# Expert jobs of 128 tokens instead of 256, tokens stationary in the up products, and the token gather moved one job further ahead

## The diff under test

A job is now 128 pairs (`CAP` = 128, one block). In the up products the *tokens* are stationary and 512 columns of a whole matrix move, so the hidden values come out with tokens on partitions (`hid_rows`) and are transposed on PE (`transpose_hidden`) before they are split. `atg`, `xg` and `y_sb` have one buffer each. PE runs the down products of job g - 1 in the body of job g, behind the up products of job g and the transposes of job g + 1; the last job's stand in a new `finish` behind the loop, where the job count is read a second time. The semaphores of the pieces are split into `up_hi`/`up_lo` (pieces 0 to 3) and `w2_hi`/`w2_lo` (4 and 5). SP loads pieces 0 to 3 of job g + 1 ahead of pieces 4 and 5 of job g. POOL gathers for job g + 2 ahead of the scatter of job g - 1. `places` compares against four multiples of 128 instead of two of 256, and the lists have 20 blocks instead of 26. The new bodies, by engine (what they replace is printed above):

```diff
-CAP = 256
+CAP = 128
-NB = (JOBS + 1) * BL
+NB = (JOBS + 2) * BL
...
         def jobs(eng, start, body, finish):
...
+            finish(eng.value_load(jobs_i[0:1, 1:2], min_val=JOBS_MIN - 1, max_val=JOBS - 1))
...
             def load_pieces(g, qs):
...
                 for q in qs:
+                    if q >= 4:
+                        if not first(g):
+                            sp.wait_ge(w2_lo, 2 * g + q - 3)
+                    elif not first(g):
+                        sp.wait_ge(up_lo, 4 * g + q + 1)
...
                     load_piece(e, q, q)
+
+            def load_job(g):
+                load_pieces(g + 1, range(4))
+                load_pieces(g, (4, 5))
...
+            def scatter_rows(g):
+                if not first(g):
+                    pool.wait_ge(landed, 16 * g)
+                pool.tensor_copy(scatter_i[:, :], lst[:, bass.ds(g, 1), 1]).then_inc(scatter_i_ready, 1)
+                pool.wait_ge(scatter_i_ready, g + 1)
+                pool.wait_ge(down_used, 2 * g + 12)
+                pool.sem_inc(pool_turn, 1)
+                pool.indirect_dma_start(
+                    out=y_rows, out_offset=bass.IndirectOffsetOnAxis(ap=scatter_i[:, 0:1], axis=0),
+                    in_=y_sb[:, :], in_offset=None).then_inc(landed, 16)
...
+            def body(g):
+                pool.wait_ge(tg_full, g + 2)
+                gather_tokens(g + 2)
                 if not first(g):
+                    scatter_rows(g - 1)
...
+            def tokens_hi(g):
+                act.wait_ge(tg_full, g + 1)
+                act.copy(atg[:, 0, :, :], tg_psum()).then_inc(tg_hi, 1)
+
+            def hidden_hi(g):
+                act.wait_ge(ht_full, g + 1)
+                act.wait_ge(down_full, 2 * g + 10)
+                act.copy(hid_t[:, 0, :, :], ps[:, HT_BANK, :].rearrange("p (j n) -> p j n", j=IC)).then_inc(hid_hi, 1)
...
+            def body(g):
+                if not first(g):
+                    hidden_hi(g - 1)
                 act.wait_ge(w1_used, g + 1)
                 split_hi(g + 1, (0, 1))
+                act.wait_ge(up_full, g + IC + 1)
+                act.wait_ge(hid_f, g + IC)
+                act.activation(silu[:, 0, 0:INTER], ps[:, 0, :], ACT.Silu).then_inc(silu_done, 1)
+                tokens_hi(g + 1)
                 split_hi(g + 1, (2, 3))
+                act.wait_ge(down_full, 2 * g + 10)
+                split_hi(g, (4, 5))
...
+            def weighted(g):
+                if not first(g):
+                    dve.wait_ge(landed, 16 * g)
+                w = lst[:, bass.ds(g, 1), 2].bitcast(F32)
+                for h in range(2):
+                    dve.wait_ge(down_full, 2 * g + h + 11)
+                    dve.tensor_scalar(y_sb[:, h * HALF:(h + 1) * HALF], ps[:, DOWN_BANKS[h], 0:HALF], w, None, ALU.mult).then_inc(down_used, 1)
...
+            def body(g):
+                if not first(g):
+                    hidden_lo(g - 1)
+                split_lo(g + 1, (0, 1))
+                dve.wait_ge(silu_done, g + IC + 1)
+                if not first(g):
+                    dve.wait_ge(ht_full, g)
+                dve.tensor_tensor(hid_rows[:, :], silu[:, 0, 0:INTER], ps[:, 1, :], ALU.mult).then_inc(hid_f, 1)
+                tokens_lo(g + 1)
+                split_lo(g + 1, (2, 3))
+                if not first(g):
+                    weighted(g - 1)
+                split_lo(g, (4, 5))
...
+            def up(m):
+                for k in range(KC):
+                    last = mm3(ps[:, m, :], lambda s: atg[:, s, k, :], lambda s: w13[m][s][:, k, :], k == 0, k == KC - 1)
+                return last
+
+            def transpose_hidden(g):
+                pe.wait_ge(hid_f, g + IC + 1)
+                for j in range(IC):
+                    last = pe.transpose(ps[:, HT_BANK, j * 128:(j + 1) * 128], hid_rows[:, j * 128:(j + 1) * 128], ident[:, :])
+                last.then_inc(ht_full, 1)
+
+            def down(g):
+                pe.wait_ge(w2_lo, 2 * g + 4)
+                pe.wait_ge(hid_lo, g + IC + 1)
+                pe.wait_ge(down_used, 2 * g + 10)
+                for h in range(2):
+                    for k in range(IC):
+                        last = mm3(ps[:, DOWN_BANKS[h], 0:HALF], lambda s: hid_t[:, s, k, :],
+                                   lambda s: w2v[s][:, k, h * HALF:(h + 1) * HALF], k == 0, k == IC - 1)
+                    last.then_inc(down_full, 1)
...
+            def body(g):
+                pe.wait_ge(up_lo, 4 * g + 6)
+                pe.wait_ge(tg_lo, g + 1)
+                pe.wait_ge(hid_f, g + IC)
+                up(0).then_inc(w1_used, 1)
+                if not first(g):
+                    transpose_hidden(g - 1)
+                pe.wait_ge(up_lo, 4 * g + 8)
+                up(1).then_inc(up_full, 1)
+                transpose_tokens(g + 1)
+                if not first(g):
+                    down(g - 1)
+
+            def finish(last):
+                transpose_hidden(last)
+                down(last)
```

More of the change, by code:

```diff
@@ L277, in build @@
         gather_i_ready, scatter_i_ready = sem("gather_i_ready"), sem("scatter_i_ready")
-        xg_loaded = [sem(f"xg_loaded{i}") for i in range(BL)]
+        xg_loaded, ht_full = sem("xg_loaded"), sem("ht_full")
         tg_full, tg_hi, tg_lo, w1_used = sem("tg_full"), sem("tg_hi"), sem("tg_lo"), sem("w1_used")
@@ L517, in _ @@
                 with sp.If(count > g):
-                    load_pieces(g, range(6))
-            load_pieces(count, range(4))
-            sp.wait_ge(landed, 16 * BL * count)
+                    load_job(g)
+            sp.wait_ge(landed, 16 * count)
             for t in range(T):
@@ L607, in start @@
                 gather_tokens(0)
-            def body(g, parity):
-                pool.wait_ge(tg_full, BL * g + BL)
-                gather_tokens(g + 1)
-                if not first(g):
[L614 to L626, removed]
+                pool.wait_ge(tg_full, 1)
+                gather_tokens(1)
+            def body(g):
+                pool.wait_ge(tg_full, g + 2)
+                gather_tokens(g + 2)
+                if not first(g):
+                    scatter_rows(g - 1)
+            def finish(last):
+                scatter_rows(last)
+                pool.wait_ge(xg_loaded, 16 * last + 48)
+            jobs(pool, start, body, finish)
         @block.scalar
@@ L834, in start, with finish @@
                 split_hi(0, range(4))
[L835 to L839, removed]
+                tokens_hi(0)
+            def body(g):
+                if not first(g):
+                    hidden_hi(g - 1)
                 act.wait_ge(w1_used, g + 1)
                 split_hi(g + 1, (0, 1))
[L842 to L849, removed]
-                split_hi(g + 1, (2, 3))
-            jobs(act, start, body)
+                act.wait_ge(up_full, g + IC + 1)
+                act.wait_ge(hid_f, g + IC)
+                act.activation(silu[:, 0, 0:INTER], ps[:, 0, :], ACT.Silu).then_inc(silu_done, 1)
+                tokens_hi(g + 1)
+                split_hi(g + 1, (2, 3))
+                act.wait_ge(down_full, 2 * g + 10)
+                split_hi(g, (4, 5))
+            def finish(last):
+                hidden_hi(last)
+            jobs(act, start, body, finish)
         @block.vector
@@ L1333, in _, with tokens_lo @@
                                   ps[0:P, down_bank(u), 0:HALF], ALU.add).then_inc(down_used, 1)
[L1336 to L1341, removed]
+            def tokens_lo(g):
+                dve.wait_ge(tg_hi, g + 1)
+                dve.tensor_tensor(atg[:, 1, :, :], tg_psum(), atg[:, 0, :, :].bitcast(F32), ALU.subtract).then_inc(tg_lo, 1)
@@ L1343, in start @@
             def start():
-                tokens_lo(0, 0)
-            def body(g, parity):
-                split_lo(g, (4, 5))
+                tokens_lo(0)
+            def body(g):
+                if not first(g):
+                    hidden_lo(g - 1)
                 split_lo(g + 1, (0, 1))
[L1349 to L1356, removed]
+                dve.wait_ge(silu_done, g + IC + 1)
[3 more added lines that the diff above has]
+                tokens_lo(g + 1)
@@ L1370, in _, with finish @@
+                split_lo(g, (4, 5))
+            def finish(last):
+                hidden_lo(last)
+                weighted(last)
+            jobs(dve, start, body, finish)
             for t in range(T):
@@ L1624, in transpose_tokens @@
             def transpose_tokens(g):
[L1625 to L1629, removed]
+                pe.wait_ge(xg_loaded, 16 * g + 16)
+                if not first(g):
+                    pe.wait_ge(tg_lo, g)
+                for k in range(KC):
+                    last = pe.transpose(tg_psum()[:, k, :], xg[:, k * 128:(k + 1) * 128], ident[:, :])
+                last.then_inc(tg_full, 1)
+            def up(m):
+                for k in range(KC):
+                    last = mm3(ps[:, m, :], lambda s: atg[:, s, k, :], lambda s: w13[m][s][:, k, :], k == 0, k == KC - 1)
```

(1 more changed line is left out.)

110 lines of the change are left out of this document (44 added, 66 removed).

## What the kernel has to compute

```python
def h_of(x2, w1, w3): return silu(x2 @ w1.T) * (x2 @ w3.T)      # INTER = 512
y = sum over e of cw[t, e] * (h_of(x2, w1[e], w3[e]) @ w2[e].T)   # 8 experts, 2 per token
z = h_of(x2, sw1, sw3) @ sw2.T                                    # shared expert, all tokens
x = x + y + z
```

## Baseline

| | |
|---|---|
| median of 3 runs | 1522.69 us (1518.67 to 1528.34) |
| the profiled execution | 1518.79 us, span 1517.0 us, mean granted clock 0.846 |
| busy over the span: PE, DVE, ACT, POOL | 1089.7 (72%), 931.7 (61%), 537.5 (35%), 584.5 us (39%) |
| DMA | 270.51 MB, mean 178 GB/s |
| chain that ended last, by engine | POOL 32%, PE 25%, DVE 14%, issue 13%, DMA 12% |
| weight pieces in the expert stages | 64 issues of 768 KB (35 `eraw`, 29 `raw`) |
| gathers and scatters of the jobs | 20 and 18 |

### Its profile

One profiled execution on the slowest core, in us unless ns is written; L12 is line 12 of the kernel. 1 busy time (PEld: TensorE's weight loads), 2 busy tenths in 40 slices (PEclk: granted clock), 3 DMA queues, 4 the chain that ended last, 5 costly groups with the idle time before them and its releaser, 6 DMA issues.

```text
span 1517.0 us, 17192 instructions
## 1 busy us (share of the span) xinstructions
PE 1089.7 (72%) x6361; PEld 942.8 (62%) x6361; DVE 931.7 (61%) x1695; ACT 537.5 (35%) x754; POOL 584.5 (39%) x578
## 2 busy tenths in 40 slices
PE   6965555555525677989999995008769999999991
PEld 5953333333315677977778774008559999999991
DVE  6548777777749875535444445453786556556564
ACT  3314343333316774104443342011333234444440
POOL 0037777777740000027777777760000001211210
PEclk9978777867767778999999995558977999999996
DMA  9756666666657311367777676644111256756745
GB/s 337 297 183 196 199 195 199 198 195 199 197 160 190 88 63 42 117 205 231 218 219 219 188 240 208 191 130 93 63 61 53 105 229 221 239 207 205 238 139 173
DMA packets 81360, 270.51 MB, mean 178 GB/s; under 512 B 15618, under 2 KB 37416, under 8 KB 80661
## 3 DMA queue, kind: packets, MB, share of 16 engines
q0 software_dynamic: 35296, 148.26, 32.4%
q1 hardware_dynamic: 42502, 107.11, 22.9%
q10 hardware_dynamic: 3488, 14.16, 2.4%
HBM read 236.29 MB, written 33.19 MB: 178 GB/s over the span
## 4 chain that ended last, share of the span: by engine, by line
POOL 32%; PE 25%; DVE 14%; issue 13%; DMA 12%; ACT 3%; SPq 0%; POOLq 0%; DVEq 0%; ACTq 0%
POOL dense_logits L569 12%; POOL ring_s L558 10%; POOL ring_d L564 9%; PE ps L1382 7%; PE ps L1384 7%; PE ps L1383 7%; DMA xg<-xf_rows,gather_i 3%; DMA ring_d<-table_dst,dst_i 3%; DMA y_rows<-y,scatter_i 3%; DVE mxv L1065 3%; DVE stats L868 1%; PE ps L1473 1%; DVE de L1075 1%; DMA dl_b<-dense_logits 1%; PE ps L1628 1%
## 5 line engine op out<-in xcount | busy, mean ns | idle before, releaser
L978 DVE TENSOR_TENSOR ring_s<-ring_s,ring_d 128x776 f32<-128x776 f32 (+1 forms) x168 | 162.0, 965 | 269.7 <-DMA ring_d<-table_dst,dst_i 269.6
L558 POOL DMA_INDIRECT ring_s<-table_src,src_i x168 | 167.7, 998 | 373.4 <-DVE fd_stage L907 311.8
L1438 PE MATMUL ps<-hot_s,hot_d 128*125 128x512 f16 (+1 forms) x840 | 179.3, 377 | 164.4 <-DVE hot_s L985 164.3
L1438 PEld LDWEIGHTS ps<-hot_s,hot_d 128*125 128x125 f16 x840 | 112.9, 174 | 231.0 <-DVE hot_s L985 174.6
L569 POOL DMA_INDIRECT dense_logits<-logits,cell_i x168 | 205.5, 1223 | 51.4 <-issue 50.9
L564 POOL DMA_INDIRECT ring_d<-table_dst,dst_i x168 | 163.8, 975 | 51.2 <-issue 51.2
L679 ACT ACTIVATE hot_d<-iota_h,dst_bias 128x626 f16<-128x626 f16 x84 | 68.6, 816 | 222.0 <-PE ps L1438 217.6
L1382 PE MATMUL ps<-atg,we 128*128 128x256 f32 x432 | 122.1, 283 | 2.2 <-DVE atg L1340 2.2
L1383 PE MATMUL ps<-atg,we 128*128 128x256 f32 x432 | 121.1, 280 | 0.0
L1384 PE MATMUL ps<-atg,we 128*128 128x256 f32 x432 | 121.1, 280 | 0.0
L1382 PE MATMUL ps<-wp,at 128*125 128x384 f32 x300 | 104.6, 349 | 7.7 <-DVE at L891 4.1
(11 more groups left out here) (240 smaller groups left out, 2623.2 us busy)
## 6 DMA issues: line engine op xcount, KB each, us to landing
eraw<-in_moe_w_dram SPq DMA_DIRECT2D x35, 768.0 KB, 6.4
raw<-in_moe_w_dram SPq DMA_DIRECT2D x29, 768.0 KB, 6.2
dense_logits<-neg ACTq DMA_DIRECT2D x1, 12288.0 KB, 41.3
mix_w<-in_qkv_wT_dram SPq DMA_DIRECT2D x18, 384.0 KB, 6.3
dl_a<-dense_logits SPq DMA_DIRECT2D x2, 2187.5 KB
dl_b<-dense_logits SPq DMA_DIRECT2D x2, 2187.5 KB
y_in<-y_rows SPq DMA_DIRECT2D x5, 672.0 KB
ring_s<-table_src,src_i POOLq DMA_INDIRECT x168, 4.1
```

The source lines that it names most:

```text
L558: pool.indirect_dma_start(out=ring_s[:, j, 0:WL[l]], out_offset=None, in_=table_src[l], in_offset=bass.IndirectOffsetOnAxis(ap=src_i[:, t: ...
L978: dve.tensor_tensor(ring_s[:, j, 0:WL[l]], ring_s[:, j, 0:WL[l]], ring_d[:, j, 0:WL[l]], ALU.add).then_inc(z_ready[l], 1)
L1438: last = pe.matmul(ps[0:P, b, o:o + s1 - s0], hot_d[:, j, c * P:(c + 1) * P], hot_s[:, j, s0:s1], start=start and (n <= 5 or n == 9), stop ...
```

## Expected

PE bounded the expert jobs before; after, DMA 14.4, DVE 14.1 and PE 13.7 stood almost level. With 0.6 for waits, thirteen 15.0 us periods plus start and end gained 37.3 us: 1485 us, range 1468 to 1508.

## On the chip

The kernel now needs 4.1% less time.

The changed kernel takes 1461.97 us (median of 4 runs, 1459.95 to 1466.49) where the kernel before, run beside it, takes 1523.43: a ratio of 0.959, 95% interval 0.955 to 0.964. The forecast was 1485 with a range down to 1468.

The account below looks back on a forecast made before the run.

Parts of the forecast that it names:

- I take 14.4: DMA in the expert jobs: 5.50 MB a job at the 383 GB/s measured after the shared expert, 14.4 us a job.
- 338: DMA rate in GB/s if full, from 294 at share 0.87 where a scatter and two gathers lie: 16.3 us a job.
- The rule that I weighed: DMA: the skill's share of HBM, about 358 GB/s a core, would give 15.4 us a job; a reason to look slow.
- The allowance of 0.6 a job: Expert jobs: 0.6 us (0 to 1.5) added for waits among DMA, DVE and PE, making the period 15.0 us.
- The walk through one job: Order of work on all engines within one job: closes on 14 to 15 us, with about 4 us cover for weights.
- The start: First job: 2.5 us (0 to 4) charged because six pieces and a gather are issued at once, filling the queue.
- The end: After the last up products: splits, hidden low, down 4.2, result 0.6, scatter 3.6, leaving the loop 1.6; 22 us.
- Rival E: Expert jobs: the gather still stalls PE, as before by 1.2 us a job; 1501 us, chance 0.04.
- A: Expert jobs: queues hide everything, as at 423 GB/s, and DVE sets 14.0 us a job; 1472 us, chance 0.15.
- B: Expert jobs: DMA sets the pace at 338 to 360 GB/s, 15.8 to 16.8 us a job; 1496 to 1508, chance 0.17.
- C: Ring of raw weight slots: landings of 13.6 us make a round of 18.3 us a job; 1528 us, chance 0.07.
- D: PE's waits drop its clock: near 1500 us at 0.85, slower than the kernel before at 0.7; chance 0.05.

Follow-up runs that it names:

- experiment 1: Changed kernel with DVE's low split of w2 cut to 256 of 1536 columns and later loads of pieces 4 and 5 to 96: 1465.45 us, period 13.66.
- experiment 2: Changed kernel without the up products' third term, low split of w2 cut to 256 of 1536 columns, DMA whole: 1457.47 us, 12.95 us a job over six periods.
- experiment 3: Changed kernel without the up products' third term, pieces 4 and 5 loading 96 of 1536 columns from job 1, DVE whole: 1457.40 us, period 13.13.
- experiment 4: Changed kernel with POOL's scatter of job g - 1 put back ahead of the gather for job g + 2: 1546.79 us, 1.016 of the kernel before.
- experiment 6: Kernel before with CAP = 128 alone, weights stationary, old order of gather and scatter: 1626.43 us, 1.071 of the kernel before.

## Afterwards

### Why the prediction was right and wrong

**PE, right, and closer than its terms.** 13.7 us a job forecast, 13.66 measured, and experiment 1 shows that it alone sets the period. That the sum is met to 0.04 is in part luck. In the job from 1317.33 to 1330.99 the up products take 8.49 us (8.2 forecast), the down products 4.25 (4.2) and the ten transposes 0.92 (1.3). The 0.128 for a transpose came from twelve that ran right behind a wait; in a job without one, 1241.81 to 1243.04, they took 0.103 each.

**DMA, the first step that failed.** "I take 14.4: its mix of nine or ten pieces to two indirect transfers is nearest to the new one" was mis-sized: 12.95 to 13.1 us (experiment 2). The 383 GB/s is a mean of unlike parts: 310 in the first 4 us (share 0.89), 409 and 333 in the next two stretches of 4 us, then 423 over 9 us; what lowered the 333, at share 0.99, the trace doesn't tell. And 338, the rate divided by the share in a stretch that wasn't full, is no capacity: the same division makes 344 of experiment 1 (296 GB/s at share 0.86), and the changed kernel carries 402 without being bound by its queues. Of the three rows the largest was the one that tells what the queues can do: 423 forecast 13.0 us. "Indirect transfers always lowered the rate" did not hold: with a gather and a scatter in each job experiment 2 carries 425. The rule that I weighed pulled the same way, and it was the wrong one. The 358 GB/s of the Trainium skill (DMA: Bandwidth & Descriptors, Specifications) is, by the skill's HBM Reference (Specifications (TRN2)), a core's share when both cores of a pair stream; for a core that streams alone the same section gives about 425, and the runs agree with that: 402 GB/s over 177 us, 425 over 78 when nothing else bound the job. This kernel runs on one core, so that is the figure that should have stood beside the row of 423.

**DVE, mis-sized.** 14.1 forecast, 13.13 measured (experiment 3). The sum took mean durations, 1.755 for a split, though splits that stand back to back start closer together. DVE's timeline of the changed kernel:

```profile
1334.06 1.76 DVE L1220 TENSOR_TENSOR we<-eraw,we 128x1536 fp32r<-128x1536 f32 x1 [0.17 <-ACT we L814]
1335.73 1.75 DVE L1220 TENSOR_TENSOR we<-raw,we 128x1536 fp32r<-128x1536 f32 x1
1337.40 1.14 DVE L1375 TENSOR_SCALAR y_sb<-ps,lst 128x384 f32<-128x384 f32 x2
```

1334.06 to 1335.73 is 1.67 for an instruction listed with 1.76, and 1335.73 to 1337.40 is 1.67 for one listed with 1.75. The row for PE was read by starts in the same prediction, DVE's was not.

**The allowance of 0.6 a job, wrong.** It was taken because three engines seemed level. They stand at 13.66, 13.13 and 12.95, so the longest hides the other two. The walk through one job found 4 us of cover for the pieces and no late wait on PE; in that it was right, and the added 0.6 contradicted it. Putting the DMA term right would not have mended the sum by itself: DVE's 14.1 and the allowance still stood above PE. With them the period was 15.0 for 13.66: 13 x 1.34 = 17.4 us of the 21 by which the last scatter came early.

**The start, wrong.** 2.5 us were charged for the full queue at the first job. From the first transposes to those of job 1 it took 11.28 us, 11.2 forecast without the charge, and the period behind it was 13.2, shorter than the rest, so the charge should have been 0 or a little less: some 3 us. The stage also began 0.65 us earlier (1224.55). That makes the 21 us; the other 2.5 between 1485 and 1462 are 0.7 outside the stage, and a median that lies 2.0 us over its profiled execution where 3.8 were forecast.

**The end, right in sum.** 22 us forecast; 1412.95 to 1435.06 is 22.1. The end of the chain that ended last:

```profile
1423.75 0.70 DVE hid_t L1366
...
1430.58 0.63 DVE y_sb L1375
1431.25 0.54 issue
1432.02 3.04 DMA y_rows<-y_sb,scatter_i
```

Hidden low is done at 1424.45, 11.5 us after the last second up product (12.0 forecast); down took 6.1 us where 4.2 were forecast, at a granted clock of 0.50 from 1424.6 to 1427.8 us, behind a wait of 6.07 us, and of 1.00 after that; and the 1.6 for leaving the loop wasn't needed.

**The gather, right.** It lands before its tokens are wanted, and PE doesn't wait; experiment 4 gives the price of the old order, 85 us. Rival E had put a gather that still stalls PE at 16 us, a stall as long as before; behind a scatter in half-length jobs it isn't a fixed stall but a loop.

**The rivals.** A, "the queues hide everything", is what happened, with one change: it had DVE setting 14.0 us, and PE sets 13.66. It came out at 1472 with the charge for the start in it, and so outside what was needed. B and C didn't come: landings in `raw` took 11.7 us at worst in the first jobs and 8.0 after them. D didn't come either (clock 0.99), but experiments 4 and 6 show its mechanism: the clock is 0.86 over the jobs where PE waits 3.5 to 4.4 us in each, and 0.76 to 0.81 in the jobs of experiment 6 that begin with a wait of 1.55 to 2.40 us. The range was too narrow below because all its terms leaned the same way: it reached to period 13.7 and kept the 2.5 us at the start.

### What to carry to other kernels

When several engines come out level, find out how long each one is by itself before adding an allowance for their meeting; the longest may hide the rest. Size a queue by the best rate that it held for several microseconds, and an in-order engine by the distance of starts. Smaller tiles pay when they cut empty slots and when the instruction that is repeated keeps its long moving side; and if jobs get shorter, look at every chain of fixed latency that was hidden in the longer job.

### What was not expected of the hardware

A DMA share of 1.00 doesn't mean that the queues are full: the changed kernel shows 1.00 at 402 GB/s, with room that experiment 2 uses at 1.02 and 425. In experiment 6 the granted clock was 0.50 from 1303.3 to 1308.6 us, in a stretch where PE was busy all the time with 128-column products, behind a wait of 2.13 us. The short products alone don't keep it down: in the job ahead of it, which began with a wait of 1.19 us, it was 1.00 throughout. Nor is the length of the wait all: in the kernel before, the job from 1270.20 us began with a wait of 1.60 us and kept 1.00.
